# A channel's reversed transpose written by VectorE instead of TensorE, and two groups of loads in another order

### Which function is being tuned?

```python
x_0, x_05, x_1 = (x[:, :C0], x[:, C0:C - C0], x[:, C - C0:])
x_0 = _group_conv(x_0, conv0_w[None] * Y0[..., None, None], conv0_b, 1)       # 3x3
Fre = _frft2d(x_05, _frft_mat(H, alpha), _frft_mat(W, alpha))
Mix = jnp.concatenate([Fre.real, Fre.imag], axis=1)
Mix = _group_conv(Mix, conv05_w[None] * Y[..., None, None], conv05_b, 0)      # 1x1
Fre_out = jax.lax.complex(Mix[:, :C1], Mix[:, C1:])
IFRFT = jnp.abs(_frft2d(Fre_out, _frft_mat(H, -alpha), _frft_mat(W, -alpha))) / (H * W)
fre = jnp.fft.rfft2(x_1)
mix = jnp.concatenate([fre.real, fre.imag], axis=1)
mix = _group_conv(mix, conv1_w[None] * Y1[..., None, None], conv1_b, 0)       # 1x1
x_1 = jnp.fft.irfft2(jax.lax.complex(mix[:, :C0], mix[:, C0:]), s=(H, W))
out = jnp.concatenate([x_0, IFRFT, x_1], axis=1)
out = conv2(out)                                                             # 3x3, 96 -> 96
return x + out                                                               # x before the norm
```

### What was edited?

The second transpose leaves TensorE's program. VectorE copies the plain transpose as before, and then writes the reversed one itself from the same PSUM bank: column 0, and columns 127 to 1 read backwards. In the program of the DMA issues, the loads of `mixin` now stand ahead of the four loads of the pixels.

```diff
@@ program of SP, step
                 strip_loads = k % 2 == 0 and 0 <= u < STEPS
                 if t == -4:
                     sp.wait_ge(credited, 1)
-                if k % 2 == 0 and 0 <= t + 4 < STEPS:
-                    load_pixels(t + 4)
                 if strip_loads:
                     load_mixed(u)
                     if u % S:
                         load_planes(u)
+                if k % 2 == 0 and 0 <= t + 4 < STEPS:
+                    load_pixels(t + 4)
                 if k % 2 == 0:
                     if f < NS * S:
                         load_raw(f)
@@ program of TensorE, transposes
                 pe.wait_ge(ht_sb, before(f))
-                pe.transpose(ps_ht[:, 0:N], image, EYE)
-                pe.transpose(ps_ht[:, N:2 * N], image, FLIP).then_inc(ht_ps, 1)
+                pe.transpose(ps_ht[:, 0:N], image, EYE).then_inc(ht_ps, 1)
@@ program of VectorE, transposed
                 dve.wait_ge(ht_ps, done(f))
                 dve.wait_ge(h_ps, before(f))
-                cp(htsb.rearrange("p a b -> p (a b)"), ps_ht[:, 0:2 * N]).then_inc(ht_sb, 1)
+                cp(htsb[:, 0, :], ps_ht[:, 0:N])
+                cp(htsb[:, 1, 0:1], ps_ht[:, 0:1])
+                cp(htsb[:, 1, 1:N], ps_ht[:, 1:N][:, ::-1]).then_inc(ht_sb, 1)
```

### What did one profiled run look like?

How to read it: one execution, slowest core, us unless ns; L and a number is a source line. 1 busy time by engine, 2 the same in 40 slices (tenths; PEclk the granted TensorE clock), 3 DMA queues, 4 the chain that set the end, 5 groups by cost and what they waited for, 6 DMA issues and landing times. The chain is left out here.

```text
span 3650.2 us, 121464 instructions
## 1 busy us (share of the span) xinstructions
PE 3527.4 (97%) x45484; PEld 2279.9 (62%) x45484; DVE 2922.6 (80%) x7722; ACT 2690.2 (74%) x5850; POOL 1377.0 (38%) x904
## 2 busy tenths in 40 slices
PE   5899999999999999999999999999999999999877
PEld 4666666666666666666666666666666666666444
DVE  5578888787887878888788878878888788877776
ACT  3577777777777778777787777777777787777664
POOL 1033333334333434334343333343333343344444
PEclk9999999999999999999999999999999999999989
DMA  7898989889898998989889898998989889888654
GB/s 230 225 252 233 255 226 260 238 254 252 226 263 229 250 255 237 251 232 255 236 252 250 232 257 228 249 256 234 252 228 258 235 253 248 215 220 216 178 152 123
DMA packets 797750, 857.58 MB, mean 235 GB/s; under 512 B 63590, under 2 KB 661300, under 8 KB 797172
## 3 DMA queue, kind: packets, MB, share of 16 engines
q1 hardware_dynamic: 797172, 849.82, 84.2%
HBM read 576.81 MB, written 272.76 MB: 233 GB/s over the span
## 5 line engine op out<-in xcount | busy, mean ns | idle before, releaser
L781 PE MATMUL bank<-tb,u 96*32 96x256 f32 x27648 | 1610.7, 382 | 37.1 <-DVE arena L1317 36.8
L1092 POOL TENSOR_TENSOR arena<-arena 32x512 f32<-32x512 f32 x512 | 660.5, 1290 | 2202.3 <-ACT arena L961 2198.1
L781 PEld LDWEIGHTS bank<-tb,u 96*32 96x32 f32 x27648 | 853.6, 109 | 640.6 <-issue 81.0
L751 PE MATMUL bank<-arena,cur_w 128*32 128x256 f32 x6144 | 760.6, 382 | 36.5 <-issue 14.1
L996 ACT ACTIVATE dr<-bank,b0c 32x256 f32<-32x256 f32 x512 | 237.1, 463 | 672.9 <-PE bank L751 666.6
L1335 DVE SCALAR_TENSOR_TENSOR arena<-dr 96x256 f32<-96x256 f32 x513 | 433.8, 846 | 336.5 <-ACT dr L978 331.8
L751 PEld LDWEIGHTS bank<-arena,cur_w 128*32 128x32 f32 x6144 | 360.0, 110 | 327.5 <-issue 41.8
L758 PE MATMUL bank<-arena,cur_fft 128*32 128x512 f32 x1024 | 531.9, 601 | 0.0
L756 PE MATMUL bank<-arena,cur_freq 101*32 101x512 f32 x1024 | 531.9, 600 | 0.0
L726 PE MATMUL bank<-gmat,tsb 128*128 128x256 f32 x2048 | 529.3, 381 | 2.4 <-ACT arena L987 1.1
L1064 POOL TENSOR_TENSOR arena<-arena 128x1024 f32<-128x1024 f32 (+1 forms) x193 | 457.8, 2372 | 15.1
(11 more groups left out here) (153 smaller groups left out, 5422.4 us busy)
## 6 DMA issues: line engine op xcount, KB each, us to landing
planes<-arena SPq DMA_DIRECT2D x512, 320.0 KB, 4.9
arena<-planes SPq DMA_DIRECT2D x256, 384.0 KB
stat_raw<-in_x SPq DMA_DIRECT2D x182, 512.0 KB, 5.9
arena<-in_x SPq DMA_DIRECT2D x704, 128.0 KB, 4.7
arena<-in_x SPq DMA_DIRECT2D x176, 384.0 KB, 5.3
out<-arena SPq DMA_DIRECT2D x176, 384.0 KB, 4.8
arena<-in_x SPq DMA_DIRECT2D x256, 256.0 KB, 4.1
arena<-planes SPq DMA_DIRECT2D x256, 256.0 KB
```

Source lines behind the costliest of these rows:

```text
L751: last = mm(ps_c0[odd * G:(odd + 1) * G, 0:2 * N], cur_w0[n % 2][:, dw, odd, :], here[:, :, dw:dw + N], start=(dw == 0), stop=(dw == 2))
L781: last = mm(bank[j * G:(j + 1) * G, w * 2 * N:(w + 1) * 2 * N], u2[:, m, dw, third * G:(third + 1) * G], tb[:, g % 2, m, 2 * quarter:2 * q ...
L1092: pool.tensor_tensor(sq[G:2 * G, 0, :], sq[G:2 * G, 0, :], sq[G:2 * G, 1, :], ALU.add).then_inc(sum_sb, 1)
```

### How fast was the old version?

| what | before |
|---|---|
| time, median of 3 | 3655.03 us (3652.25 to 3655.64) |
| the profiled execution | 3652.31 us, span 3650.2 us |
| PE busy | 3527.4 us (97%) |
| DVE busy | 2922.6 us (80%) |
| ACT busy | 2690.2 us (74%) |
| POOL busy | 1377.0 us (38%) |
| share of the 16 DMA engines, main queue | 84.2% (DMA share of a stretch from 1600 to 1800 us: 0.91) |
| granted TensorE clock | 0.991 of full speed |
| SP's issues: `load_pixels`, `load_planes`, `load_mixed` | 128 KB, 320 and 384 KB, 256 KB each |

### Faster or slower?

The kernel now needs 1.5% less time.

The changed kernel takes 3600.26 us (median of 4 runs, 3598.17 to 3600.47), the kernel before beside it 3655.34 us. The ratio is 0.9852, with an interval of 0.984 to 0.9863: 54 us less by the ratio, where the forecast of 3604 us stood for 51 us less.

What follows compares the result with a forecast made beforehand. TensorE was taken to bound the kernel where the change acts. From 3655 us, 52 us for the transpose came off and a few us were counted lost, giving 3604 us, between 3590 and 3636.

Steps and rivals of the forecast that it cites:

- main term: TensorE, middle of the run: one transpose a step less, 0.11 us each; 56 us for 512, about 52 us counted.
- The part ahead of the first strip: Some 36 steps where TensorE is not full: no gain from the transpose; VectorE's copy may cost 7 us at worst.
- VectorE pays, off the path: VectorE's copies: 732 ns in place of 425, at most 0.31 us more a step, taken from 1.0 us idle time.
- the order of the loads counted as nothing: DMA issues: moved by about 2 us, a step or more in hand, no TensorE waits in the middle; counted as nothing.
- The share of the DMA engines: DMA engines: their share of 0.91 rises by 1.5% of itself.
- The way to slower: Reversed PSUM read takes 1.5 us, VectorE's idle time runs out, steps grow about 0.2 us: 3750 us; slower 0.06.
- The milder way: Strips with a statistics piece and two folds become bound by VectorE, leaving half the gain: 3630 us.

### Why was the prediction right, and where it was not?

The forecast of 3604 us, between 3590 and 3636, met 3600.26 us. The mechanism of its main term, the time for which the transpose holds a full TensorE, held. This term, 52 us, was 3 to 9 us too large, and a term of 6.6 us for the order of the loads was missing; the two errors went opposite ways, and it is partly luck that the time came within 4 us of the forecast.

- **The main cause: one 128x128 transpose a step left the engine that sets the pace.** Before, TensorE was idle for 4.1 of 2200 us in the middle of the run, and the second transpose held it for 0.11 us a step, the distance from its start to that of the next multiplication, not the 273 ns of its record. After, the same step takes 6.95 us in place of 7.06. With the second transpose put back into the changed kernel, its result unread, the time was 0.9985 of before instead of 0.9852: the transpose is worth 49 us with the new order of loads. With the new copies and the old order of loads the time was 0.9883 (0.9869 to 0.9896), 43 us. The forecast was 52.
- **Why 43 to 49 us and not 52.** 476 steps have a strip and a channel, and 476 x 0.11 = 52. Between the first and the last strip the traces show 47.2 us (old order of loads) and 45.3 to 45.4 us (new order). Part of the rest is seen: TensorE's waits between 160 and 3300 us grew from 12.4 to 15.3 us with the old order, and from 5.7 to 8.4 us with the new one, in one trace each. That takes 3 us off; that shorter steps leave loads and ScalarE less time is the likely reason and was not tested. The other 2 to 4 us of the traces were not traced to a cause.
- **The part ahead of the first strip gave nothing,** as forecast: it took 151.0 us before and 153.0 us after. In six kernels, one profiled execution each, it took 150.1 to 154.1 us. With the new order of loads and both transposes on TensorE it took 152.3 us, so these 2 us cannot be put down to VectorE's copies, for which the forecast had allowed 7 us here.
- **VectorE pays, off the path.** The three copies last 292 + 149 + 280 = 721 ns, forecast 732, in place of 425. They overlap, so that from the first start to the last end they take 0.55 us (1705.11 to 1705.66 us in the trace), 0.13 us more than the one copy; the forecast had allowed up to 0.31. With one copy of 425 ns instead, all else as in the changed kernel, the time was 0.9856 against 0.9852: no price is seen in the time. It is taken from idle time in front of VectorE's next operation, where it waited for ScalarE. The idle time that the forecast looked at went from 1.01 to 0.83 us a step; it had allowed for a fall of 0.42.
- **What failed: the order of the loads counted as nothing.** The argument was that issues move by 2 us with a step or more in hand, and that TensorE shows no idle time in the middle. The new order alone, with both transposes on TensorE, gave 0.9982 (0.9973 to 0.999), 6.6 us. The loads of the pixels wait for ScalarE to free their buffer, and in the old order the loads for the mixing stood behind this wait: 129.3 us of it in 2200 us, 2.4 us with the new order. TensorE had no step in hand in the first strips: it waited 5.8 us for these loads, in 3 waits, one of them of 2.8 us for a load that went out at 167.43 us and goes out at 164.41 us in the new order, where the three waits are gone. In the middle the reading was wrong as well: the two groups that it read, the big product and the second transpose, show no idle time, but the first convolution, which it left out, has 4.1 us of it. These are waits at the first strips of images, 4.4 us over the run, and 0.2 us with the new order.
- **The share of the DMA engines** was forecast to rise by 1.5% of itself, with the shorter time. It rose from 84.2% to 89.0% over the run, 5.7% of itself, and from 0.91 to 0.94 in the stretch from 1600 to 1800 us, most of it by the order of the loads: with this alone it was 87.9%.
- **The way to slower** supposed a reversed read from PSUM several times slower than a plain one, 1.5 us, and a step longer by 0.2 us. The read takes 280 ns for 127 columns, and the copy of the 128 columns forwards takes 292. The 0.2 us does not follow from the forecast's own numbers: 1.5 + 0.28 + 0.17 for the new copies, less 0.43 for the old one and 1.0 us of idle time, is 0.5 us a step before any overlap. The milder way, some strips bound by VectorE and half the gain lost, did not come either: without VectorE's further copies the kernel was no faster.

Two statements of the Trainium skill bear on this. "TensorE: Matmul & The Clock Gate", in its part on PE-mode transpose, gives about 275 ns for a 128x128 transpose inside a kernel (for bf16), with a copy by VectorE needed behind it; the record here is 273 ns in f32, which agrees. Had that duration been taken as the cost, the estimate would be 512 x 0.275 = 141 us; the measured 43 to 49 us show that here the distance between starts counts. "VectorE: DVE Perf Modes", in its section on the TRN2 errata, gives 120 cycles plus one per element at 0.96 GHz for a copy from PSUM, by which the three copies would be estimated at 258, 126 and 257 ns; the trace has 292, 149 and 280 ns, some 23 to 34 ns more, and agrees that most of a short copy is its fixed part.

### What carries over to other kernels?

Where one engine is full in every step, the worth of taking an instruction off it is at most about the distance from its start to the next one's start, times the steps in which the engine is full (52 us by this count here, 43 to 49 measured), and the receiving engine needs idle time in each of those steps, which the groups' idle column shows. Before a change of the order of DMA issues is counted as nothing, look at what the issuing engine itself waits for: in a queue issued in program order a wait for one buffer delays every load behind it, so the load that is wanted first, and whose buffer is free first, should stand in front. Look at every group of the full engine, not only at the largest, and at the start of the run: here 8.0 of the 12.4 us for which TensorE waited lay in the first nine strips.

### What did the runs show that was not expected?

The share of time in which the 16 DMA engines are busy rose although the bytes stayed the same, and by more than the shorter run explains. The main queue (packets, MB, share), before:

```profile
q1 hardware_dynamic: 797172, 849.82, 84.2%
```

with the order alone, in a span 0.2% shorter:

```profile
q1 hardware_dynamic: 797172, 849.82, 87.9%
```

with the reversed transpose alone, in a span 1.2% shorter:

```profile
q1 hardware_dynamic: 797172, 849.82, 85.5%
```

and with both:

```profile
q1 hardware_dynamic: 797172, 849.82, 89.0%
```

So the order of the loads, not the faster steps, raised the share, while TensorE waited less (5.7 us in place of 12.4). A higher share of DMA time was here no sign of a kernel nearer to a limit by DMA; why packets take longer in the new order was not tried.
